# One order of 32 pipelined blocks: residual in place, pads late, output projection ahead of the experts' last layer

**Profile.** One profiled execution on the slowest core, in us unless ns is written; L12 is line 12 of the kernel. 1 busy time (PEld: TensorE's weight loads), 2 busy tenths in 40 slices (PEclk: granted clock), 3 DMA queues, 4 the chain that ended last, 5 costly groups with the idle time before them and its releaser, 6 DMA issues. The chain is left out here.

```text
span 3350.8 us, 60124 instructions
## 1 busy us (share of the span) xinstructions
PE 2760.0 (82%) x22080; PEld 1891.8 (56%) x22080; DVE 2353.0 (70%) x5922; ACT 1489.5 (44%) x2625; POOL 1196.6 (36%) x1761
## 2 busy tenths in 40 slices
PE   0778888888888888888888888888888888888875
PEld 0456555565565665555665555565555566555553
DVE  5576777766777676777676777766777766677754
ACT  0334444444444344444344544444545444444444
POOL 2333333434333333333333433333433333433331
PEclk9988998888898888998888998888998888898987
DMA  3111110111110111110111110011111011111010
GB/s 108 44 43 43 44 41 10 41 42 44 44 41 16 35 42 44 44 41 21 30 43 43 44 43 24 26 44 42 45 44 33 16 44 42 44 44 27 19 41 5
DMA packets 125115, 128.44 MB, mean 38 GB/s; under 512 B 30484, under 2 KB 111768, under 8 KB 124568
## 3 DMA queue, kind: packets, MB, share of 16 engines
q1 hardware_dynamic: 100248, 74.22, 8.0%
q0 software_dynamic: 24576, 50.38, 5.8%
HBM read 18.85 MB, written 4.98 MB: 7 GB/s over the span
## 5 line engine op out<-in xcount | busy, mean ns | idle before, releaser
L805 ACT ACTIVATE probs<-scores 128x768 f32<-128x768 f32 x512 | 401.3, 812 | 270.1 <-PE scores L1547 235.7
L1471 PE MATMUL work<-w_k,xh 128*128 128x512 f16 x1024 | 304.9, 379 | 18.6 <-DVE arena L1101 18.6
L764 ACT ACTIVATE tanh_a<-work 128x512 f32<-128x512 f32 x256 | 152.8, 597 | 345.4 <-PE work L1471 343.6
L628 POOL TENSOR_TENSOR o_sb<-arena 128x512 f32<-128x512 f32 x128 | 134.3, 1049 | 443.5 <-DVE arena L1101 443.5
L1545 PE MATMUL scores<-arena 128*128 128x256 f16 (+1 forms) x1024 | 285.5, 286 | 5.4 <-DMA arena<-o_sb 5.3
L1546 PE MATMUL scores<-q,k 70*128 70x256 f16 (+3 forms) x1024 | 276.2, 286 | 0.0
L1522 PE MATMUL work<-ident,arena 128*128 128x128 f32 x1024 | 185.9, 325 | 105.1 <-DVE arena L1154 83.4
L694 POOL DMA_DIRECT2D q<-o_sb x128 | 69.5, 543 | 494.8 <-ACT o_sb L795 494.1
L1547 PE MATMUL scores<-mask,identb 128*128 128x128 bf16 x1024 | 238.2, 249 | 0.0
L1562 PE MATMUL pv<-vs,probs 128*128 128x65 f32 x1024 | 226.8, 308 | 3.5 <-ACT probs L805 3.5
L1564 PE MATMUL pv<-vs,probs 128*128 128x65 f32 x1024 | 226.4, 307 | 0.0
(11 more groups left out here) (327 smaller groups left out, 7375.2 us busy)
## 6 DMA issues: line engine op xcount, KB each, us to landing
arena<-arena SPq DMA_DIRECT2D x512, 64.0 KB, 2.5
arena<-o_sb POOLq DMA_DIRECT2D x512, 64.0 KB, 2.4
k<-arena SPq DMA_DIRECT2D x256, 64.0 KB, 2.5
q<-o_sb POOLq DMA_DIRECT2D x256, 64.0 KB, 2.2
x_load<-in_L_attn_x SPq DMA_DIRECT2D x32, 128.0 KB, 2.1
x_keep<-in_L_attn_x SPq DMA_DIRECT2D x32, 128.0 KB, 2.1
out<-x_keep SPq DMA_DIRECT2D x32, 128.0 KB, 1.8
arena<-in_L_attn_kconv_w SPq DMA_DIRECT2D x1, 2048.0 KB
```

The source lines that it names most:

```text
L628: pool.tensor_tensor(ksq[:, t, lo:lo + HALF], ks[:, t, lo:lo + HALF], ks[:, t, lo:lo + HALF], ALU.mult).then_inc(k_squared.sem, 1)
L764: act.activation(tanh_a[:, n % 2, :], bank[:], ACT.Tanh, scale=0.5).then_inc(tanh_kg.sem, 1)
L805: act.activation(probs[kept][:], score_banks[slot][:, :, 0:3 * P], ACT.Exp).then_inc(scores_read[slot], 1)
L1471: last = pe.matmul(out_ap, lhs(a, j), rhs(b, j), start=start and n == 0, stop=stop and n == total - 1)
```

**Timings so far.**

| | before |
|---|---|
| median of 3 runs | 3344.14 us (3343.49 to 3657.3) |
| profiled execution: its own time, its span | 3352.49 us, 3350.8 us |
| TensorE matmuls (PE) busy | 2760.0 us, 82% |
| weight loads (PEld) busy | 1891.8 us, 56% |
| VectorE (DVE) busy | 2353.0 us, 70% |
| ScalarE (ACT) busy | 1489.5 us, 44% |
| GpSimd (POOL) busy | 1196.6 us, 36% |
| granted clock, mean | 0.89 |

**Task.**

```python
x = x + layernorm(attn(layernorm(x)))
x = x + layernorm(ffn(layernorm(x)))

def attn(x):                       # 16 heads of 64
    q, k, v = x @ Wq, short_conv(x @ Wk), short_conv(x @ Wv)   # conv: 4 taps, SiLU
    q, k = group_rmsnorm(q), group_rmsnorm(k)                  # by head
    cum = cumsum(log_sigmoid(x @ Wf + bf))                     # by head
    s = causal(q @ k.T / 8 + cum[t] - cum[s])
    o = rmsnorm(softmax(s) @ v) * onw * silu(x @ Wg)
    return o @ Wo

def ffn(x):                        # 16 heads of 8, then 4 experts of which 2 count
    h = rms(x, n1_w)
    q, k, v = rms(h @ wq.T), rms(h @ wk.T), h @ wv.T
    a = softmax(causal(q @ k.T * 8 ** -0.5)) @ v @ wo.T
    a[:, :, :32] = 0
    x = x + a
    xf = rms(x, n2_w)
    w = top2(softmax(xf @ gate_w.T))
    o0 = gelu(xf @ e0_up.T) @ e0_down.T
    o1 = silu(xf @ e1_w1.T) * (xf @ e1_w2.T) @ e1_down.T
    o2 = gelu(gelu(gelu(xf @ l1.T) @ l2.T) @ l3.T) @ l4.T
    o3 = gelu(gelu(xf @ e3_down.T) @ e3_up.T) @ e3_out.T
    moe = w0 * o0 + w1 * o1 + w2 * o2 + w3 * o3
    moe[:, :, :32] = 0
    return x + moe
```

**Patch.** Every engine's list of stages gets another order, and so do the uses of the two work banks. The projections q10, k11 and q11 come ahead of pairs 4 to 7 of the second attention's scores; k10 is projected in one go. The transposes of k and q stand between the experts' layers. The output projection `wo` and its residual come ahead of the experts' last layer `down`. Pads, their transposes and their copies go to the end of the period. The residual stream is kept in place in one of two buffers (`x2s`, taken in turn by blocks), so the first norm writes straight into it; the copy of the 32 muted channels (`keep_head`) and its signal fall away, and the final norm also works in place. The root of the second attention's q and k moves on VectorE from behind the split of hT to between the first two copies of attention outputs.

```diff
-WORK = ([("A", "q00"), ("A", "k00"), ("A", "cum"), ("A", "k01"), ("A", "q01"), ("A", "k10"), ("C", "qk"), ("A", "q10"),
-         ("A", "k11"), ("A", "q11")]
+WORK = ([("A", "q00"), ("A", "k00"), ("A", "cum"), ("A", "k01"), ("A", "q01"), ("A", "k10"), ("A", "q10"), ("A", "k11"),
+         ("A", "q11"), ("C", "qk")]
         + [("A", n) for n in ("kT0", "qT0", "kT1", "qT1", "kT2", "qT2")]
-        + [("B", "oB0"), ("B", "oB1"), ("A", "kT3"), ("A", "qT3"), ("B", "aT"), ("E", "down0"), ("E", "down1"),
-           ("B", "wo0"), ("B", "wo1"),
-           ("A", "g00"), ("A", "g01"), ("A", "g10"), ("A", "g11"), ("X", "xT"), ("X", "gate_logits"), ("C", "kpT"), ("C", "qpT"),
-           ("B", "xfT"),
-           ("B", "route"), ("B", "e1a"), ("B", "e1b"), ("X", "v00"), ("X", "v01")])
+        + [("B", "oB0"), ("B", "oB1"), ("A", "kT3"), ("A", "qT3"), ("B", "aT"), ("B", "wo0"), ("B", "wo1"),
+           ("E", "down0"), ("E", "down1"),
+           ("A", "g00"), ("A", "g01"), ("A", "g10"), ("A", "g11"), ("X", "xT"), ("X", "gate_logits"),
+           ("B", "xfT"), ("B", "route"), ("B", "e1a"), ("B", "e1b"), ("X", "v00"), ("X", "v01"), ("C", "kpT"), ("C", "qpT")])
...
-        x2 = sb("x2", [P, TT, D])
+        x2s = [z, sb("x2", [P, TT, D])[:]]
         ss_f, t_f, rs_f = (sb(f"xf{i}", [P, TT]) for i in range(3))
         xf = sb("xf", [P, TT, D])
-        x2_sq = ex_out = xf
+        x2_sq = xf
...
-        x2_head = signal("x2_head", "B", 1)
...
-                pool.wait_ge(x2_head.sem, seg.of(x2_head, 1))
-                pool.tensor_tensor(x2_sq[:], x2[:], x2[:], ALU.mult).then_inc(x2_squared.sem, 1)
+                x2 = x2s[seg.offset["B"] % 2]
+                pool.tensor_tensor(x2_sq[:], x2, x2, ALU.mult).then_inc(x2_squared.sem, 1)
...
-                ("C", square_b), ("C", weight_q), square_k(1, 0), ("C", norm_b), square_k(1, 1),
+                square_k(1, 0), square_k(1, 1), ("C", square_b), ("C", weight_q),
                 ("A", lambda s: stack_q(s, 0)), ("A", lambda s: stack_q(s, 1)), ("A", lambda s: stack_q(s, 2)),
-                ("A", lambda s: stack_q(s, 3)), ("X", rstd_a), ("E", rstd_f), ("B", square_x2),
+                ("A", lambda s: stack_q(s, 3)), ("C", norm_b), ("E", rstd_f), ("X", rstd_a), ("B", square_x2),
...
-
-            def keep_head(seg):
-                act.wait_ge(z_ready.sem, seg.at("B", z_ready, TT))
-                act.wait_ge(f_norm.sem, seg.at("B", f_norm, 0))
-                act.activation(x2[:, :, 0:MUTE], z[:, :, 0:MUTE], ACT.Copy).then_inc(x2_head.sem, 1)
...
-                ("C", copy_hT), tanh_kg_of("k10"), ("C", copy_qk), attend_b(4, 5), project_q("q10"),
-                ("B", lambda s: copy_outT_b(s, 0)), tanh_kg_of("k11"), project_q("q11"), attend_b(6, 7),
-                ("A", lambda s: tanh_of_v(s, 3)), ("E", fetch_gelu), gelu_of("e2a", h2a), gelu_of("e3a", h3a),
-                ("B", lambda s: copy_outT_b(s, 1)), gelu_of("e0", h0), gelu_of("e2b", h2b), ("C", copy_v), gelu_of("e3b", h3b),
-                turn("kT", k_turned, 0), turn("qT", q_turned, 0), gelu_of("e2c", h2c), ("E", fetch_exp),
-                turn("kT", k_turned, 1), turn("qT", q_turned, 1), turn("kT", k_turned, 2), turn("qT", q_turned, 2), attend_a(0),
+                tanh_kg_of("k10"), ("C", copy_hT), project_q("q10"), tanh_kg_of("k11"), project_q("q11"), attend_b(4, 5), ("C", copy_qk), ("B", lambda s: copy_outT_b(s, 0)),
+                attend_b(6, 7), ("E", fetch_gelu), gelu_of("e2a", h2a), gelu_of("e3a", h3a),
+                ("A", lambda s: tanh_of_v(s, 3)), ("B", lambda s: copy_outT_b(s, 1)), turn("kT", k_turned, 0),
+                gelu_of("e0", h0), turn("qT", q_turned, 0), gelu_of("e2b", h2b), ("C", copy_v), turn("kT", k_turned, 1),
+                gelu_of("e3b", h3b), turn("qT", q_turned, 1), gelu_of("e2c", h2c), ("E", fetch_exp), turn("kT", k_turned, 2),
+                turn("qT", q_turned, 2), attend_a(0),
                 turn("kT", k_turned, 3), attend_a(1), turn("qT", q_turned, 3), ("B", copy_aT), attend_a(2, 3),
-                ("B", keep_head), attend_a(4), tanh_kg_of("g00"), tanh_kg_of("g01"),
+                attend_a(4), tanh_kg_of("g00"), tanh_kg_of("g01"),
                 attend_a(5), tanh_kg_of("g10"), tanh_kg_of("g11"), ("X", copy_xT), attend_a(6),
-                ("X", gate), ("C", copy_k_pads), ("C", copy_q_pads), ("B", copy_xfT), attend_a(7), ("B", tanh_e1), ("B", route), ("B", hi_e1), ("B", keep),
-                v_unit(0), v_unit(1), v_unit(2), ("A", turned_y))
+                ("X", gate), ("B", copy_xfT), attend_a(7), ("B", tanh_e1), ("B", route), ("B", hi_e1), ("B", keep),
+                v_unit(0), v_unit(1), v_unit(2), ("C", copy_k_pads), ("C", copy_q_pads), ("A", turned_y))
...
-                x1 = x1s[seg.offset["C"] % 2]
-                dve.wait_ge(x2_head.sem, seg.at("C", x2_head, 0))
-                if "B" in seg.offset:
-                    wait_used(dve, seg, ["wo0", "wo1"])
+                x1, z = x1s[seg.offset["C"] % 2], x2s[seg.offset["C"] % 2]
+                if "E" in seg.offset:
+                    dve.wait_ge(out_ready.sem, seg.at("E", out_ready, 1))
...
+                x2 = x2s[seg.offset["B"] % 2]
                 for t in range(TT):
                     bank, slot = filled(seg, f"wo{t}")
-                    dve.wait_ge(f_norm.sem, seg.at("B", f_norm, 0))
                     dve.wait_ge(z_ready.sem, seg.at("B", z_ready, TT))
-                    dve.tensor_tensor(x2[:, t, MUTE:], bank[:, 0:D - MUTE], z[:, t, MUTE:], ALU.add)\
+                    dve.tensor_tensor(x2[:, t, MUTE:], bank[:, 0:D - MUTE], x2[:, t, MUTE:], ALU.add)\
...
-                    dve.tensor_scalar(xf[:, t, :], x2[:, t, :], rs_f[:, t:t + 1], None, ALU.mult)\
+                    dve.tensor_scalar(xf[:, t, :], x2s[seg.offset["B"] % 2][:, t, :], rs_f[:, t:t + 1], None, ALU.mult)\
...
-                        acc = x2[:, t, MUTE:]
+                        acc = x2s[seg.offset["E"] % 2][:, t, MUTE:]
...
-                stats(seg, f_stats, lambda t: x2[:, t, :], stats_f, mv_f)
+                stats(seg, f_stats, lambda t: x2s[seg.offset["E"] % 2][:, t, :], stats_f, mv_f)
 
             def finish(seg):
                 dve.wait_ge(f_rstd.sem, seg.of(f_rstd, 2))
                 dve.wait_ge(f_stats.sem, seg.of(f_stats, 4))
+                ex_out = x2s[seg.offset["E"] % 2]
                 for t in range(TT):
-                    dve.tensor_scalar(ex_out[:, t, :], x2[:, t, :], mv_f[:, t, 0:1], rs_x[:, t:t + 1],
+                    dve.tensor_scalar(ex_out[:, t, :], ex_out[:, t, :], mv_f[:, t, 0:1], rs_x[:, t:t + 1],
                                       ALU.subtract, ALU.mult).then_inc(f_norm.sem, 1)
                 dve.wait_ge(f_norm.sem, seg.of(f_norm, TT))
                 dve.wait_ge(x1_copied.sem, seg.at("E", x1_copied, 1))
-                dve.tensor_tensor(x1_keep[:], ex_out[:], x1_keep[:], ALU.add).then_inc(out_ready.sem, 1)
+                dve.tensor_tensor(x1_keep[:], ex_out, x1_keep[:], ALU.add).then_inc(out_ready.sem, 1)
...
-                sum_qk("k", 0, 0), ("C", layernorm_o), ("C", stats_of_b), silu_kg("k01"), sum_qk("q", 0, 1),
-                ("C", layernorm_b), sum_qk("k", 0, 1), ("C", split_hT), silu_kg("k10"), ("C", root_b),
-                sum_qk("q", 1, 0), sum_qk("k", 1, 0), silu_kg("k11"), sum_qk("q", 1, 1), sum_qk("k", 1, 1), ("A", root_qk),
-                ("A", lambda s: scale_qk(s, 0)), silu_v(3), gelu_lo("e2a", h2a), gelu_lo("e3a", h3a), ("A", lambda s: scale_qk(s, 1)),
-                gelu_lo("e2b", h2b), turn("kT", k_turned, 0), turn("qT", q_turned, 0), gelu_lo("e0", h0), turn("kT", k_turned, 1),
-                turn("qT", q_turned, 1), gelu_lo("e3b", h3b), turn("kT", k_turned, 2), turn("qT", q_turned, 2),
-                ("B", outputs_b), turn("kT", k_turned, 3), turn("qT", q_turned, 3), gelu_lo("e2c", h2c), copy(0), copy(1), ("E", lambda s: mix(s, (0, 1, 2, 3))), ("E", stats_of_out),
-                copy(2), ("X", stats_x), ("E", finish), ("B", residual_b), ("X", layernorm_x), ("C", pads), copy(3), ("C", first_norm),
-                silu_kg("g00"), silu_kg("g01"), ("B", normalize_b), copy(4), silu_kg("g10"), silu_kg("g11"),
-                ("X", split_xT), copy(5), ("X", gates), ("B", split_xfT), ("A", lambda s: sum_o(s, 0)), copy(6), ("B", route),
+                sum_qk("k", 0, 0), ("C", layernorm_o), ("C", stats_of_b), silu_kg("k01"), ("C", layernorm_b),
+                sum_qk("q", 0, 1), sum_qk("k", 0, 1), silu_kg("k10"), ("C", split_hT), sum_qk("q", 1, 0),
+                silu_kg("k11"), sum_qk("k", 1, 0), sum_qk("q", 1, 1), sum_qk("k", 1, 1), ("A", root_qk),
+                ("A", lambda s: scale_qk(s, 0)), gelu_lo("e2a", h2a), gelu_lo("e3a", h3a), silu_v(3),
+                turn("kT", k_turned, 0), turn("qT", q_turned, 0), ("A", lambda s: scale_qk(s, 1)), gelu_lo("e2b", h2b),
+                turn("kT", k_turned, 1), turn("qT", q_turned, 1), gelu_lo("e0", h0), turn("kT", k_turned, 2),
```

(22 more changed lines are left out.)

**Forecast.** TensorE, busy 82% of the span, was taken as the bound. Per period, 6 us of waits plus 2 to 4 us of clock, less 2 us, left 6 to 8 us; over some 31 periods about 215 us: 3130 us (3020 to 3270).

**Outcome.** The edit saved 3.5% of the run time.

The changed kernel takes 3227.95 us (median; 3224.43 to 3230.18) against 3344.06 us, a ratio of 0.9652, 95% interval 0.9633 to 0.9671. The prediction was 3130 us, between 3020 and 3270. One of the four runs of the kernel before took 3657.3 us, in a slower state, and the ratio leaves it out.

A forecast was written before the change was run, and what follows sets the result against it.

The forecast's parts named there:

- four of them: TensorE's waits per period: gate projection, x's transpose and xf's transpose about 2.3 us each, head transposes 2.6 us; 6 of 9.5 us saved.
- the holes cost twice: Behind TensorE's waits the clock falls to about half; two stretches of 5 to 7 us come back in part, 2 to 4 us.
- the residual's way past the final layer norm: Output projection moved ahead takes the residual out from behind that norm's 2.06 us GpSimd wait; the wait goes only in part.
- a transpose of x that starts 3 us earlier: Pads and first norm leave VectorE's stretch between residual and gate, so x's transpose starts about 3 us earlier.
- less 2 us for new waits: Deduction per period for waits the new order creates, leaving a saving of 6 to 8 us.
- full periods alone: The saving per period was taken over some 31 full periods, giving about 215 us.
- The head transposes spread between the experts' layers: Head transposes on TensorE, adding 2.6 us of waits per period, may lose 1 us of it when spread.
- VectorE was to keep its load: No arithmetic is removed, so VectorE and ScalarE were expected to keep their load.
- The feared other side: Early k transposes and down's wait for root and residual each cost 2 us over savings: about 3450 us; slower 0.09.

**Why the prediction was right in its direction and nearly twice too large in its sum.**

The main cause of the gain: the pads' transposes and the wait for ScalarE's copy of them left the stretch between the transpose of x and the routing. In the kernel before, TensorE waited there 2.36 us in every period for that copy, behind another hole of about 2.3 us ahead of x's transpose, and the two holes were followed by 13.4 us at half clock, some 6.7 us each. With pads late alone, and all else as before, the kernel took 3243.5 us, 0.968 of the time of the kernel before (3351.5 us, measured beside it), against 0.965 for the whole change, with overlapping intervals; 6.5 us of the 13.4 us at half clock were left. That the half clock was much of the price is shown by a kernel in which nothing was moved and no wait taken away: 32 matmuls per period that nobody reads, put into those two holes, brought the granted clock from 0.89 to 0.95 and the time to 0.970. So moving the pads is enough for nearly the whole gain. That the rest of the change would have given little without it is not shown: no run has the rest alone, and since filled holes, pads late and the whole change all come within 0.5% of one another, the gains of the parts do not add up.

Step by step:

- The prediction had waits of TensorE as the limit, and four of them as the target, 9.5 us per period, of which it counted 6 us as saved. 8.6 us went; 0.9 us ahead of x's transpose is left.
- It had the holes cost twice, by the half clock behind them, and gave that 2 to 4 us per period, from two stretches. The size is right: 3.8 us, which is the 4.38 us by which the loss at half clock fell (from 10.98 to 6.60 us), less 0.6 us that fell on waits. The place is in part luck: the two stretches, behind the transposes of x and xf, gave only 1.8 us of the 4.38 us; 1.9 us came from a stretch behind the first gate projection's wait for the residual, and 0.7 us from one earlier in the period. The Trainium skill says of the gate ("TensorE: Matmul & The Clock Gate", Part 1: The HAM clock gate) that the slow level is the default, and that activity releases it. The filled holes agree with it: the granted clock rose from 0.89 to 0.951.
- It counted on the residual's way past the final layer norm and on a transpose of x that starts 3 us earlier. The transpose did start 5.8 us earlier in the period (63.8 instead of 69.6), but routing gained little by it: it starts 6.6 us earlier, and with pads late alone, where x's transpose starts only 1.5 us earlier, it already starts 5.3 us earlier. The rest was waited away ahead of the forget gate's projection. With the output projection put back behind the experts' last layer (the residual still ahead of the final norm), the changed kernel took 0.9627 of the time of before, no longer than with it.
- The term that was mis-sized is "less 2 us for new waits". New and longer waits came to about 9.5 us per period: 3.8 us ahead of the forget gate's projection, 2.1 us at the turned outputs of the second attention, 1.5 us at the pads' new place, 1.1 us ahead of down, 1.0 us more in the third layer of an expert. Two smaller waits, 2.0 us, went beside the four. All waits fell from 14.22 to 13.41 us, and not by 4 us (6 us less 2 us). So 4.60 us per period came and not 6 to 8.
- The sum had full periods alone. Over the 31 steps from the first block to the last the profiled runs differ by 139 us, but behind the last cumulation of the forget gate the changed kernel takes 14.7 us more, 13.3 us of them clock (26.6 us more at half clock). So 124 us are left there, and 116 us between the medians, instead of 214.
- The head transposes spread between the experts' layers were to save 1 us. Their wait only moved, to the next user of the same two banks (the turned outputs). With the first half of the period put back to the old order the kernel took 0.9655, the same.
- VectorE was to keep its load. It has as many instructions, but 47.8 us more busy time: two scalings, told below, take 1.9 us longer in 30 of the 32 blocks.
- The feared other side, new waits that cost 2 us more than is saved, did not come; but the new waits were of that kind. Its price of about 3450 us was worked out loosely: twice 2 us over 31 periods would be 3468 us.

Where the rest went: in the changed kernel the gate's SiLU is ready before xf is scaled, so GpSimd's squaring (1.90 us) and gating (2.17 us) of the attention's output run back to back beside the scaling. VectorE's two scalings then take 4.03 us instead of 2.11 us, and everything behind them on VectorE is late. With GpSimd held back until xf was scaled, they took 0.48 us, which shows the cause; but the same GpSimd work then held up the gates and the pads, routing came 0.3 us earlier, and the time was the same (0.9654). With the hole ahead of the forget gate's projection filled with unread matmuls instead, the changed kernel took 0.968: the clock given back there was no gain, since routing waits for VectorE either way.

What stays open: the changed kernel and the six tried beside it, with quite different waits, all came to 95.4 to 96.1 us per period. In the five with the residual ahead of the final norm, routing starts within 74.8 to 75.3 us of the period, whatever the waits and the clock ahead of it; VectorE's 10 us from the sum of squares of xf to the split of its transpose may be the reason, but that is argued and not shown. No run took GpSimd's work out of all of that stretch, which would show what it is worth. For the kernel with pads late alone and the one with filled holes the common pace was not traced.

**What to carry to other kernels.**

A wait of two microseconds on TensorE may cost more behind it than it lasts: read the granted clock behind each hole, and price a hole by filling it with unread matmuls before rewriting the order; where the filling gains nothing, look for another engine that sets the pace. When stages are reordered, sum all waits and not those that the change is aimed at; in-order engines pass a wait on to the next user of the same bank. Before moving work on VectorE, look at what GpSimd runs in that stretch.

**What the runs showed of the hardware.**

Scalings, casts and operations on two tensors that VectorE reads from SBUF and writes there ended only when the GpSimd instruction beside them did, one for one: two scalings that take 0.28 us each with GpSimd held back took 1.9 and 2.2 us beside GpSimd instructions of 1.90 and 2.17 us; a cast of 0.28 us took 1.18 us beside one of 1.04 us. Others did not: the split of x's transpose, which reads PSUM, kept its 0.43 us beside GpSimd's gating in the kernel before, and sums along a row (128x512 from SBUF) took 0.67 us beside a GpSimd instruction of 1.04 us as in the mean of all. The Trainium skill describes it ("SBUF — State Buffer", section "SBUF: two separate sides"): VectorE and GpSimd share one pair of ports; an operation of VectorE takes it if it runs in a mode that uses two ports or has two inputs from SBUF, and who starts first holds it for the whole instruction while the other is blocked. The trace agrees, and adds that GpSimd's next instruction gets its turn between two of VectorE: the pair of scalings waited out two. It differs for small GpSimd instructions: an addition of two tensors on VectorE kept its 0.43 us beside one of 0.70 us on 128x2 elements. Lines of the changed kernel for both, VectorE's and then GpSimd's:

```profile
1639.95 0.43 DVE L1396 TENSOR_TENSOR x_keep<-x,x_keep 128x256 f32<-128x256 f32 x1
...
1676.81 0.67 DVE L1119 TENSOR_REDUCE root_qk<-arena 128x8 f32<-128x512 f32 x1
```

```profile
1639.53 0.70 POOL L597 TENSOR_TENSOR rs_a<-t_a,mhalf 128x2 f32<-128x2 f32 x1
...
1676.64 1.04 POOL L626 TENSOR_TENSOR o_sb<-arena 128x512 f32<-128x512 f32 x1 [14.23 <-DVE arena L1094]
```

Unread matmuls of 1.80 us in the hole ahead of xf's transpose, and as many in the one ahead of x's, kept the granted clock at 1.00, the level of 2.4 GHz, through that stretch of nearly every period (0.4 us per period at half clock is left from 68 us on), where without them it fell to 0.50, the level of 1.2 GHz, for 13.4 us, some 6.7 us behind each hole.
